# A two-layer decoder on eight cores: each core finishes only its own 128 tokens, three layer norms take their root from GpSimd, and the products of zeros are placed anew

## The chip, the cores and the metric

The kernel runs on the eight cores of one Trainium2 chip. A core has five engines with queues of their own: TensorE (PE, matrix products into PSUM; PEld is its weight load), VectorE (DVE), ScalarE (ACT, functions from tables that have to be loaded), GpSimd (POOL) and SyncE (SP, which issues the DMAs). The queues are in order; an instruction that waits for a semaphore holds back everything behind it on its engine. The metric is the device time of the slowest core, in microseconds; smaller is better.

## The reference, cut to what matters

`x` is (2, 512, 128) in float32, the context (2, 77, 128). Six stages follow each other, each adding to `x`:

```python
x = x + L0_attn(layernorm(x))         # window of 32, 16 heads of 8, rotary, RMS norm of heads, pair mix
x = x + L0_xattn(layernorm(x), ctx)   # cross attention, 16 heads
x = x + L0_ffn(layernorm(x))          # 128 -> 512, gelu -> 128
x = x + L1_attn(layernorm(x))         # linear attention with silu, causal, a gate and a norm inside
x = x + L1_xattn(layernorm(x), ctx)   # cross attention with a key mask
x = x + L1_ffn(layernorm(x))
def layernorm(x): return (x - mean(x)) / sqrt(var(x) + 1e-5)
def L1_ffn(x):                        # x is now (2, 512, 128)
    base = x @ W_base + b_base
    h = relu(x @ W_enc[n] + b_enc[n])                       # eight experts n, 32 wide
    losses[n] = mean((h @ W_dec[n] + b_dec[n] - x) ** 2)    # over the 512 tokens of a row of the batch
    a = connected_idx[argmin(losses)]                       # one expert for the whole row
    mid = relu(x @ W_down[a] + b_down[a])                   # 64 wide
    return base + mid @ W_up[a] + b_up[a]
```

The choice of the expert needs all 512 tokens of a row. What comes after the choice is independent for each token.

## The kernel before, in words

Cores 0 to 3 all compute row 0 of the batch, cores 4 to 7 all compute row 1, each the whole row from the first instruction to the store; of each four, one core's output is used. No core talks to another. Within a core the 512 tokens are two halves (`b` = 0, 1) of 256, and each half is two blocks of 128 tokens (`NC` = 2): tokens on partitions in `X[b]` (128 x 2 x 128), features on partitions in `xnT[b]` (128 x 256) after the transposes of `transpose_xn`. The program of each engine is an explicit list of calls at the end of its block, written out by hand; semaphores carry the order between engines. The two halves are interleaved in these lists, so that one half's products stand in the other's waits.

A layer norm (`rsqrt_ln`, lines 412 to 421, and `normalise`, L724) is: statistics on DVE (L716, L719), the reciprocal root on ACT as `exp(-0.5 ln(var + eps))` (L418, L421), the scaling on DVE (L724), transposes on PE (L1145), a copy from PSUM on ACT (L431 or L428). `Ln` and `Exp` lie in one table set, gelu and silu in two others, and the list of ACT loads them by hand (L405, L408, L411). In the first FFN this alternates: gelu tables, gelu of half 0, logarithm tables, root of half 1, gelu tables, gelu of half 1, logarithm tables, roots of both halves for the next norm, silu tables.

PE's list of that stage is `ffn_hidden(0)`, `cross_output(1, 0)`, `cross_setup(1)` (keys and values of the second cross attention, L1270 to L1286, behind a wait for the last gelu of half 0), `transpose_xn(1, LN_F0)`, `ffn_output(0)`, `ffn_hidden(1)`, `ffn_output(1)`.

The last FFN: `encoder_bias` and `encoders` (L1466, L1472), the encoded tokens copied by ACT (L560), `gram` (L1490) on PE, which accumulates over both halves what the losses need, `loss_terms` and `weigh_gram` (L936 to L950) on DVE, `losses` (L1499, L1502) on PE, and `choose` (L977 to L988) on DVE, which ends in `chosen`, a 0/1 row over the eight experts. Then the weights of the chosen expert are summed out of all eight: `choose_down` multiplies `w_down` (128 x 512) by `chosen` and reduces it (L992 to L998), `choose_up` does so with `w_up` (65 x 1024, L1002 and L1007), of which GpSimd multiplies one half (L396). With them PE runs `adapter_down` (L1508), ACT the relu (`middle`, L567), PE `adapter_up` (L1516), DVE adds into `X` for each half (L729), and SP stores both halves (L324, 128 KB each). `base` (L1478) runs in between. The bias rows of four stages are added to `X` by GpSimd (`add_bias`, L360).

`keep_warm(bank, n)` (L1133) issues `n` products of zeros (128 x 128 by 128 x 512 in bf16) into a bank that nobody reads at that time; 82 of them stand in PE's list, 14 at the very start. They wait for nothing but their place in the list.

Of the kernel before, what the change touches and what calls it, by code (L numbers as in the profile page):

```python
# [27 lines left out]
NCORES = 8  # L28
P = 128
# [24 lines left out]
NE, EH, ER = 8, 32, 64  # L54
GR = 2 * P + 1
# [7 lines left out]
def part(r):  # L63
# [12 lines left out]
              of_expert=NE // 2, number=NE, falling=NE)  # L76
# [14 lines left out]
def decoder_kernel(nc, d, out):  # L91
    with ExitStack() as ctx:
# [21 lines left out]
        def w(key, name):  # L114
# [11 lines left out]
        eps = sb("eps", [P, 3])  # L126
        ones = sb("ones", [P, P])
# [3 lines left out]
        b_downT = sb("b_downT", [ER, NE])  # L131
# [3 lines left out]
        routes = sb("routes", [P, NE, NE])  # L135
# [13 lines left out]
        rstd = sbs("rstd", [P, NC])  # L149
        oT = sbs("oT", [P, T])  # L150
# [57 lines left out]
        chosen = sb("chosen", [P, NE])  # L208
        route_t = sb("route_t", [P, NE, NE])
        w_down_t = win_exp[0][:, 0, :].rearrange("p (r n) -> p r n", n=NE)  # L210
        w_down_s = sb("w_down_s", [P, ER])
        b_down_t = sb("b_down_t", [ER, NE])
        b_down_s = sb("b_down_s", [ER, 1])
        w_up = sb("w_up", [ER + 1, P, NE])
        w_up_t = win_exp[1][0:ER + 1, 0:2, :].rearrange("p g k -> p (g k)").rearrange("p (e n) -> p e n", n=NE)
        w_up_s = sb("w_up_s", [ER + 1, P])
        mid = sbs("mid", [ER + 1, T])
# [4 lines left out]
        tables_in, rows_in, small_in, ctx_in, w_up_in = (sem(n) for n in  # L222
            ("tables_in", "rows_in", "small_in", "ctx_in", "w_up_in"))
        SMALL = 16 * 6

        eps_set, ones_set, zeros_set = sem("eps_set"), sem("ones_set"), sem("zeros_set")
        pad_zero = sem("pad_zero")
        v_room, mid_one, x_one, shift_set, stack_set = (sems(n) for n in
            ("v_room", "mid_one", "x_one", "shift_set", "stack_set"))
# [30 lines left out]
        enc_ps, enc_done, xsq_done, gram_done, down_ps, mid_done = (sems(n) for n in  # L260
            ("enc_ps", "enc_done", "xsq_done", "gram_done", "down_ps", "mid_done"))
        expert_ps, gram_w_done, loss_step, loss_ps, picked, up_part = (sem(n) for n in
            ("expert_ps", "gram_w_done", "loss_step", "loss_ps", "picked", "up_part"))
        GRAM_W = 9
        CHOSEN, DOWN_W, DOWN_B, UP_W = 5, 8, 9, 11
# [12 lines left out]
        HALVES = range(NB)  # L278
        FIRST, LAST = (0, 1), (2, 3)
# [12 lines left out]
        def state_count(b, n):  # L292

            return n + b

# [7 lines left out]
        def _(sp):  # L303
# [12 lines left out]
            sp.dma_start(b_downT[:, :], d["b_downT"]).then_inc(small_in, 16)  # L316
# [4 lines left out]
            sp.dma_start(w_up[:, :, :], d["w_up"]).then_inc(w_up_in, 16)  # L321
            for b in HALVES:
                sp.wait_ge(x_new[b], 6)
                sp.dma_start(out[T * b:T * (b + 1)].rearrange("(c p) e -> p c e", p=P), X[b][:, :, :]).then_inc(stored, 16)  # L324
            sp.wait_ge(stored, 16 * NB)
# [4 lines left out]
        def _(pool):  # L330
            pool.memset(zeros[:, :], 0.0).then_inc(zeros_set, 1)  # L331
            for i, value in enumerate((1e-5, 1e-6, 4e-5)):
                pool.memset(eps[:, i:i + 1], value).then_inc(eps_set, 1)
            pool.memset(xnT_row[:, 0:WIN], 0.0).then_inc(pad_zero, 1)
            pool.memset(kT_row[:, 0:WIN], 0.0).then_inc(pad_zero, 1)
            pool.memset(ones[:, :], 1.0).then_inc(ones_set, 1)
# [66 lines left out]
        def _(act):  # L403
# [9 lines left out]
            def rsqrt_ln(b, ln):  # L413

                if (b, ln) == (0, LN_ATT0):
                    act.wait_ge(eps_set, 3)
# [274 lines left out]
            square_x(1)  # L691
            copy_xnT(1, LN_F1)
            encode(1)
            middle(0)
            middle(1)


# [1130 lines left out]
```

## Time and profile before

Three runs took 148.08 to 148.43 us, median 148.33. The profiled execution itself took 148.28 us; its span, from the first to the last instruction of the slowest core, is 146.5 us, so 1.8 us lie around it.

| engine | busy us | share of the span | instructions |
|---|---|---|---|
| PE | 131.3 | 90% | 1362 |
| PEld | 89.2 | 61% | 1362 |
| DVE | 92.3 | 63% | 266 |
| ACT | 77.9 | 53% | 177 |
| POOL | 19.5 | 13% | 51 |

The chain that ended last, followed back from the last instruction, is 67% PE, 12% DVE, 11% ACT, 4% DMA. Busy time of PE is modelled and holds pipelined and zero products, so 90% doesn't say that PE is at its peak. In the rows, `L1150` is line 1150 of the kernel, `out<-in` are the program's names, `x8` the count of instructions merged into the row; a time in square brackets is the engine's idle time before it and whom it waited for. A float32 product is two instructions in the rows (x2).

### The profile page before, as it was taken

To read this page: it belongs to the slowest core of one execution; us is meant where nothing else is said; L and a number is where in the kernel's file an instruction comes from. 1 tells how busy PE (TensorE), PEld (TensorE's weight loads), DVE (VectorE), ACT (ScalarE), POOL (GpSimd) and SP (SyncE) were. 2 spreads that over 40 slices of the span, in tenths; PEclk is the share of its full clock that TensorE was granted. 3 is DMA by queue.
4 is the path that set the end of the run, shared out by engine and by line. 5 is a ranking of instruction groups with operands and counts; after the bars stand their busy time and mean duration, and the time that the engine had idled before them with its cause. 6 is when DMAs were issued, how large, how long until landed. Compare 5 with 4: busy or idle time off the path is not lost.

```text
span 146.5 us, 3373 instructions; the slowest of 8 cores (144.8 to 146.5 us)
## 1 busy us (share of the span) xinstructions
PE 131.3 (90%) x1362; PEld 89.2 (61%) x1362; DVE 92.3 (63%) x266; ACT 77.9 (53%) x177; POOL 19.5 (13%) x51
## 2 busy tenths in 40 slices
PE   6689999989889999999898989998979999998872
PEld 2257775947665756779676647785637656476541
DVE  1507989393895965546685866547996815430882
ACT  3235428259617878888757770115429788441020
POOL 8400000001005100101000553001010000110210
PEclk9999999999999999999999999999999999999997
DMA  3899994000000000000000000000000000000002
GB/s 73 199 307 296 150 358 131 4 0 4 2 0 4 0 0 0 4 0 0 0 0 0 4 2 4 4 0 4 0 0 0 0 4 0 0 0 0 4 4 72
DMA packets 2738, 6.00 MB, mean 41 GB/s; under 512 B 464, under 2 KB 1633, under 8 KB 2594
## 3 DMA queue, kind: packets, MB, share of 16 engines
q1 hardware_dynamic: 2722, 5.78, 14.5%
q8 instruction: 11, 0.18, 0.5%
q14 instruction: 5, 0.04, 0.1%
HBM read 5.52 MB, written 0.26 MB: 39 GB/s over the span
## 4 chain that ended last, share of the span: by engine, by line
PE 67%; DVE 12%; ACT 11%; DMA 4%; issue 3%; SPq 1%; DVEq 0%; ACTq 0%
PE bank L1150 11%; PE bank L1322 5%; PE bank L1133 5%; DMA pack_a<-in_pack_a 4%; PE bank L1343 4%; PE bank L1145 3%; PE bank L1331 3%; PE bank L1300 3%; PE bank L1434 3%; PE bank L1490 3%; PE bank L1213 3%; PE bank L1154 2%; ACT oT_raw L514 2%; DVE shift L848 2%; ACT L408 2%
## 5 line engine op out<-in xcount | busy, mean ns | idle before, releaser
L1133 PE MATMUL bank<-zeros 128*128 128x512 bf16 x82 | 23.9, 405 | 1.3 <-POOL zeros L331 1.3
L360 POOL TENSOR_TENSOR X<-X,rows 128x256 f32<-128x256 f32 x8 | 5.8, 725 | 93.0 <-DVE xn L724 74.7
L418 ACT ACTIVATE lnv<-mv,eps 128x2 f32<-128x2 f32 x14 | 4.1, 296 | 19.8 <-DVE mv L719 19.8
L1133 PEld LDWEIGHTS bank<-zeros 128*128 128x128 bf16 x82 | 8.1, 107 | 9.1 <-issue 3.0
L848 DVE TENSOR_REDUCE shift<-bank 128x4 f32<-128x308 f32 x32 | 12.9, 469 | 1.1 <-PE bank L1300 1.0
L729 DVE TENSOR_TENSOR X<-X,bank 128x256 f32<-128x256 f32 x12 | 5.0, 420 | 9.0 <-PE bank L1154 6.8
L1322 PE MATMUL bank<-q_stack,k_stack 100*103 100x256 f32 (+1 forms) x48 | 10.4, 318 | 0.0
L839 DVE SCALAR_TENSOR_TENSOR q_stack<-bank,pack_b,q_stack 32x256 fp32r<-32x256 f32 x16 | 7.1, 476 | 4.5 <-ACT q_stack L489 4.5
L1322 PEld LDWEIGHTS bank<-q_stack,k_stack 100*103 100x103 f32 (+1 forms) x48 | 6.6, 168 | 3.9 <-ACT probs L502 1.7
L1150 PE MATMUL bank<-xnT_row,pack_b 128*128 128x256 f32 x32 | 7.9, 388 | 1.2 <-ACT xnT_row L431 0.9
L724 DVE TENSOR_SCALAR xn<-X,mv,rstd 128x128 f32<-128x128 f32 x20 | 6.1, 345 | 4.0 <-ACT rstd L421 3.9
L502 ACT ACTIVATE probs<-bank,mask_col 103x512 f32<-103x512 f32 (+1 forms) x12 | 7.8, 684 | 1.4 <-PE bank L1322 1.3
L1300 PE MATMUL bank<-k_stack,q_stack 128*128 128x308 f32 x32 | 8.3, 351 | 0.0
L716 DVE BATCH_NORM_STATS2 stats<-X 128x6 f32<-128x128 f32 x24 | 5.8, 285 | 3.5 <-DMA X<-in_x 3.2
L1145 PE MATMUL bank<-pack_a,xn 128*128 128x128 f32 x24 | 5.8, 308 | 2.3 <-DMA pack_a<-in_pack_a 1.8
L1150 PEld LDWEIGHTS bank<-xnT_row,pack_b 128*128 128x128 f32 x32 | 5.8, 189 | 3.0 <-issue 2.3
L489 ACT ACTIVATE q_stack<-bank,pack_b 128x256 fp32r<-128x256 f32 x16 | 7.1, 475 | 0.7 <-PE bank L1150 0.6
L502 ACT ACTIVATE probs<-bank 103x512 f32<-103x512 f32 (+1 forms) x12 | 6.6, 593 | 1.3 <-PE bank L1322 1.1
L431 ACT ACTIVATE xnT_row<-bank 128x256 f32<-128x256 f32 x10 | 3.8, 384 | 6.1 <-PE bank L1145 5.9
L1343 PE MATMUL bank<-probs,pack_b 103*32 103x256 f32 (+1 forms) x96 | 7.1, 386 | 0.0
L1331 PE MATMUL bank<-probs,vx 103*32 103x256 f32 (+1 forms) x96 | 6.8, 383 | 0.0
L779 DVE TENSOR_REDUCE shift_b<-bank 128x8 bf16<-128x512 f32 x8 | 5.0, 682 | 2.6 <-PE bank L1213 2.6
(202 smaller groups left out, 274.5 us busy)
## 6 DMA issues: line engine op xcount, KB each, us to landing
pack_b<-in_pack_b SPq DMA_DIRECT2D x1, 1272.5 KB, 12.2
pack_e<-in_pack_e SPq DMA_DIRECT2D x1, 782.0 KB, 14.6
pack_a<-in_pack_a SPq DMA_DIRECT2D x1, 709.5 KB, 7.9
pack_c<-in_pack_c SPq DMA_DIRECT2D x1, 514.0 KB, 11.7
pack_d<-in_pack_d SPq DMA_DIRECT2D x1, 481.0 KB, 12.3
pack_a<-in_pack_a SPq DMA_DIRECT2D x1, 400.0 KB, 6.3
pack_m<-in_pack_m SPq DMA_DIRECT2D x1, 328.0 KB, 8.3
w_up<-in_w_up SPq DMA_DIRECT2D x1, 260.0 KB
```

What stands on the lines that cost most here:

```text
L489: act.activation(q_stack[b][:, g, :], bank[b][g][:, 0:T], ACT.Identity, bias=w("b", f"bq{l}")[:, g:g + 1]).then_inc(q_high[b], 1)
L502: act.activation(probs[b][0:hi - lo, 2 * p:2 * p + 2, :], halves(bank[b][1 + p % 2])[0:hi - lo], ACT.Exp, bias=mask_col[0:hi - lo, p // 2: ...
L724: dve.tensor_scalar(norm_target(b, ln, c), norm_source(b, ln)[:, c, :], mv[b][:, c, 0:1], rstd[b][:, c:c + 1], ALU.subtract, ALU.mult).the ...
L839: dve.scalar_tensor_tensor(q_stack[b][low, g, :], bank[b][g][low, 0:T], w("b", f"bq{l}")[low, g:g + 1], q_stack[b][low, g, :].bitcast(F32) ...
L848: dve.tensor_reduce(shift[b][:, c, g, 0:GH], bank[b][g][:, 0:GK].rearrange("p (h k) -> p h k", k=S2), AX.X, ALU.max).then_inc(xa_max[b], 1)
L1133: pe.matmul(target[:, :], zeros[:, 0:P], zeros[:, :], start=True, stop=True)
L1145: mm = pe.transpose(bank[b][0][:, tok(c)], norm_target(b, ln, c), ident)
L1150: return pe.matmul(target, weights, xnT[b][:, NOW], start=True, stop=True)
L1300: pe.matmul(bank[b][g][:, 0:GK], q_stack[b][:, g, tok(c)], k_stack[l][:, g, :, :], start=True, stop=True).then_inc(xa_ps[b], 1)
L1322: mm = pe.matmul(halves(bank[b][1 + p % 2])[0:hi - lo, n, :], k_stack[l][0:STACK, g, :, :].rearrange("p h s -> p (h s)")[:, lo:hi], q_stac ...
L1331: mm = pe.matmul(bank[b][3][WIN * g:WIN * (g + 1), 0:T], vx[l][0:hi - lo, r, g, :], probs[b][0:hi - lo, NG * r + g, :], start=(r == 0), st ...
L1343: mm = pe.matmul(bank[b][0][WIN * g:WIN * (g + 1), 0:T], w("b", "same_head")[0:hi - lo, WIN * r:WIN * (r + 1)], probs[b][0:hi - lo, NG * r ...
```

## The change: what it does

Three things, in one diff.

First, after `choose` each core works on one block of 128 tokens, its own. A new input `own` (128 x 4) has a 1 for that block. GpSimd multiplies `X` and `xnT` of both halves by it and adds the four blocks up (`own_tokens`, `own_features`, `sum_own`), into `x_own` and `xT_own`, and adds the bias to `x_own`; the `add_bias` of that stage is gone. PE multiplies `xT_own` with the down weights of all eight experts, two to a product (`own_down`), and with `w_base`, both ahead of `losses`. ACT takes the four relus, all before the choice is known. `choose` gives `chosen` as four columns (two experts each, 64 partitions apiece) and one for the bias; the four blocks of `mid` are multiplied by them, two on DVE and two on ACT; five products add up in one bank (`own_up`), one DVE instruction adds them to `x_own`, and one DMA stores 64 KB. The summing of weights (`choose_down`, `choose_up`, L396) is gone, and so is the DMA of `w_up`; `w_up` and `b_down` are now columns of `pack_e`.

Second, three layer norms (half 1 ahead of the first FFN, both halves behind it) take `(var + eps) ** -0.5` on GpSimd (`power_ln`), and three table loads of ACT go.

Third, PE's list has 71 products of zeros in place of 82, at other places.

```diff
+            def power_ln(b, ln):
+                pool.wait_ge(stats_done[b], 2 * NC * (ln + 1))
+                pool.tensor_scalar(var[b][:, :], mv[b][:, :, 1], 1e-5, None, ALU.add).then_inc(var_eps[b], 1)
+                pool.wait_ge(constants_set, HALF_SET)
+                pool.wait_ge(var_eps[b], powers(b, ln))
+                pool.tensor_tensor(rstd[b][:, :], var[b][:, :], minus_half[:, :], ALU.pow).then_inc(rstd_pow[b], 1)
...
-            add_bias(1, LN_F0)
+            add_bias(1, LN_F0, (0,))
+            power_ln(1, LN_F0)
+            add_bias(1, LN_F0, (1,))
+            power_ln(0, LN_ATT1)
+            power_ln(1, LN_ATT1)
...
-            add_bias(3, LN_F1)
...
-            pool.tensor_tensor(w_up_t[:, 0:P // 2, :], w_up[:, 0:P // 2, :],
...
+            def own_tokens(b):
+                pool.wait_ge(x_new[b], ADDED[LN_F1])
+                pool.tensor_tensor(own_parts[b][:, :, :], X[b][:, :, :],
+                                   own[:, NC * b:NC * (b + 1)].unsqueeze(2).broadcast_to([P, NC, P]), ALU.mult
...
+            own_tokens(0)
+            own_features(0)
+            own_tokens(1)
+            own_features(1)
+            sum_own(ownT_parts, xT_own, own_xT, 2)
+            sum_own(own_parts, x_own, own_x, 1)
+            pool.wait_ge(own_x, 2)
+            pool.tensor_tensor(x_own[:, :], x_own[:, :], rows[:, 3, :], ALU.add).then_inc(own_x, 1)
...
             gelu(0, LAST)
-            log_exp_tables()
-            rsqrt_ln(1, LN_F0)
             cross_keys(1)
             copy_xnT(1, LN_F0)
-            gelu_tables()
             gelu(1, FIRST)
             gelu(1, LAST)
-            log_exp_tables()
-            rsqrt_ln(0, LN_ATT1)
-            rsqrt_ln(1, LN_ATT1)
...
+            def middle():
+                act.wait_ge(down_ps, 1)
+                for j in range(NPE):
+                    act.activation(mid[:, j, :], bank[1][2][:, tok(j)], ACT.Relu, bias=w("e", "b_down")[:, j:j + 1]
...
+            def own_up():
+                pe.wait_ge(picked, CHOSEN)
+                pe.matmul(bank[0][3][:, 0:P], chosen[0:NE, NPE:NPE + 1].broadcast_to([NE, P]), b_up[:, :],
+                          start=False, stop=False, skip_group_check=True)
+                for j in range(NPE):
...
+                    mm = pe.matmul(bank[0][3][:, 0:P], mid_s[:, j, :], w("e", "w_up")[:, tok(j)], start=False, stop=True,
...
-            keep_warm(bank[0][0], 1)
             window_values(0)
...
+            keep_warm(bank[0][0], 2)
             cross_sums(1, 0, 1)
...
             cross_output(1, 0)
+            keep_warm(bank[1][0], 5)
             cross_setup(1)
...
             gram(1)
+            own_down()
+            own_base()
             losses()
-            keep_warm(bank[0][0], 11)
-            base(0)
-            adapter_down(0)
-            adapter_down(1)
-            keep_warm(bank[0][0], 1)
-            base(1)
-            adapter_up(0)
-            adapter_up(1)
+            keep_warm(bank[0][0], 3)
+            own_up()
```

## Rows read from the trace of the kernel before

**Rows 1.** Spans and granted clock of the cores: the slowest.
```profile
core 7: 146.5 us, clock 0.994
```

**Rows 2.** Timeline of the tail: start, us, engine, line, operation, tiles, count.
```profile
130.39 0.38 ACT L428 ACTIVATE xnT_row<-bank 128x256 f32<-128x256 f32 x1
...
135.19 0.28 PE L1499 MATMUL bank<-loss_bias,ones 128*128 128x8 f32 x2
...
136.02 0.73 PE L1502 MATMUL bank<-pack_e,loss_gram 128*128 128x4 f32 x4 [0.55 <-DVE loss_gram L950]
...
137.74 0.22 DVE L988 TENSOR_REDUCE chosen<-route_t 128x8 f32<-128x64 f32 x1
...
138.13 1.68 POOL L396 TENSOR_TENSOR win_exp<-w_up,chosen 65x512 f32<-65x512 f32 x1 [8.36 <-DVE chosen L988]
138.60 1.22 DVE L994 TENSOR_TENSOR b_down_t<-b_downT,chosen 64x8 f32<-64x8 f32 x1
...
142.49 1.13 PE L1516 MATMUL bank<-w_up_s,mid 65*128 65x128 f32 x8 [0.17 <-DVE w_up_s L1007]
143.28 0.86 DVE L729 TENSOR_TENSOR X<-X,bank 128x256 f32<-128x256 f32 x2 [0.94 <-PE bank L1516]
```

**Rows 3.** Timeline elsewhere: 128 x 128 operations on DVE and ACT.
```profile
13.84 0.28 DVE L738 TENSOR_SCALAR mix_blocks<-pack_a 128x128 f32<-128x128 f32 x1
...
15.71 0.28 ACT L441 ACTIVATE wo_mix<-bank 128x128 f32<-128x128 f32 x1 [1.19 <-PE bank L1176]
...
75.09 0.28 DVE L919 TENSOR_TENSOR gram_w<-bank,pack_e 128x128 f32<-128x128 f32 x1
```

**Rows 4.** Timeline of the first FFN.
```profile
58.05 0.64 PE L1343 MATMUL bank<-probs,pack_b 103*32 103x256 f32 x8
...
59.74 0.38 ACT L507 ACTIVATE den_rT<-bank 128x256 f32<-128x256 f32 x1 [0.26 <-PE bank L1343]
...
62.76 0.61 PE L1154 MATMUL bank<-pack_b,oT 128*128 128x128 f32 x4
...
63.60 0.87 PE L1270 MATMUL bank<-ctxT,pack_b 128*96 128x77 f32 x8 [0.24 <-ACT oT_raw L514]
...
65.33 0.60 DVE L724 TENSOR_SCALAR xn<-X,mv,rstd 128x128 f32<-128x128 f32 x2 [0.64 <-ACT rstd L421]
...
66.11 0.38 PE L1145 MATMUL bank<-pack_a,xn 128*128 128x128 f32 x2
...
67.68 1.28 ACT L408 ACT_TABLE_LOAD   x1
...
68.12 1.89 PE L1150 MATMUL bank<-xnT_row,pack_c 128*128 128x256 f32 x8
...
70.59 2.05 PE L1361 MATMUL bank<-pack_c,oT_raw 128*128 128x128 f32 x16 [0.58 <-ACT oT_raw L514]
```

**Rows 5.** Timeline of the norm behind the first FFN.
```profile
73.73 0.25 DVE L719 BATCH_NORM_AGGREGATE mv<-stats 128x2 f32<-128x6 f32 x2
73.89 1.29 DVE L724 TENSOR_SCALAR xn<-X,mv,rstd 128x128 f32<-128x128 f32 x4
...
74.33 0.20 ACT L421 ACTIVATE rstd<-lnv 128x2 f32<-128x2 f32 x1
```

**Rows 6.** POOL's groups by line and shape: count, busy us, mean ns.
```profile
L360 POOL TENSOR_TENSOR X<-X,rows 128x256 f32<-128x256 f32 x8 | 5.8, 725 | 93.0 <-DVE xn L724 74.7 <-DVE hx L724 18.3
...
L388 POOL TENSOR_TENSOR state<-state 128x128 f32<-128x128 f32 x6 | 2.7, 455 | 2.2 <-DVE state L890 1.9
```

**Rows 7.** One tile's instructions (conn), min/median/max ns, first and last start.
```profile
L960 DVE TENSOR_SCALAR conn_wrap<-conn x1: 722/722/722, 58.8 to 58.8; 128x8 f32<-128x8 f32 x1
...
L964 DVE TENSOR_SCALAR conn<-conn x1: 171/171/171, 59.8 to 59.8; 128x8 f32<-128x8 f32 x1
```

**Rows 8.** Chain of waits: one product of zeros, start and us.
```profile
25.36 0.22 PE bank L1133
```

**Rows 9.** Busy time by stretch; behind the instruction counts the granted clock.
```profile
144.00:145.00 1.00, 0.00 (x0) 0.00 (x0) 0.14 (x1) 0.00 (x0) 0.00 (x0) 0.85 0.36 110
```

More of the change, by code:

```diff
@@ L75 @@
 PACK_E = dict(w_base=P, w_enc=NE * EH, w_down=NE * ER, b_dec=NE, w_dec=2 * P, w_decT=2 * P, same_expert=P,
-              of_expert=NE // 2, number=NE, falling=NE)
+              of_expert=NE // 2, number=NPICK, falling=NE, w_up=NPE * P, b_down=NPE)
 KEYS = 2 * WIN
@@ L130, in decoder_kernel @@
         b_enc = sb("b_enc", [1, NE * EH])
-        b_downT = sb("b_downT", [ER, NE])
+        b_up = sb("b_up", [NE, P])
+        own = sb("own", [P, NB * NC])
         conn_i = sb("conn_i", [P, NE], I32)
@@ L294, in state_count, with powers @@
             return n + b
+        def powers(b, ln):
+            return sum(1 for other in BY_POWER[b] if other <= ln)
         def norm_target(b, ln, c):
@@ L562, in encode, with pick_middle @@
                                    ).then_inc(enc_done[b], 1)
[L564 to L568 removed]
+            def middle():
+                act.wait_ge(down_ps, 1)
+                for j in range(NPE):
+                    act.activation(mid[:, j, :], bank[1][2][:, tok(j)], ACT.Relu, bias=w("e", "b_down")[:, j:j + 1]
+                                   ).then_inc(mid_done, 1)
+            def pick_middle():
+                act.wait_ge(mid_done, NPE)
+                act.wait_ge(picked, CHOSEN)
+                for j in (2, 3):
+                    act.activation(mid_s[:, j, :], mid[:, j, :], ACT.Copy, scale=chosen[:, j:j + 1]
+                                   ).then_inc(mid_picked_act, 1)
             log_exp_tables()
@@ L693, in _ @@
             encode(1)
-            middle(0)
-            middle(1)
+            middle()
+            pick_middle()
         @block.vector
@@ L1474, in encoders, with own_down, own_base @@
                 mm.then_inc(enc_ps[b], 1)
-            def base(b):
-                for c in range(NC):
-                    pe.matmul(bank[b][3][:, tok(c)], xnT[b][:, WIN + P * c:WIN + P * (c + 1)], w("e", "w_base"),
-                              start=(c == 0), stop=False, skip_group_check=True)
+            def own_down():
+                pe.wait_ge(own_xT, 2)
+                for j in range(NPE):
+                    mm = pe.matmul(bank[1][2][:, tok(j)], w("e", "w_down")[:, tok(j)], xT_own[:, :], start=True, stop=True)
+                mm.then_inc(down_ps, 1)
+            def own_base():
+                pe.wait_ge(own_xT, 2)
+                pe.matmul(bank[0][3][:, 0:P], xT_own[:, :], w("e", "w_base"), start=True, stop=False, skip_group_check=True)
             def gram(b):
```

238 lines of the change are left out of this document (119 added, 119 removed).

## The prediction

> **What bounds the kernel now.** I read the cores first: the slowest spans 146.5 us [rows 1], and all eight do the same work, so its trace speaks for all. The busy table gives no engine as the bound by itself, and the chain of waits says why: it runs mostly through PE, in the order written out in PE's list, and leaves it where a norm, a table load or the choice of the expert holds PE up. So I read the chain stage by stage, with the timeline beside it, and asked at each edit whether PE stands still there or not. The reader is to see two different places. In the tail [rows 2] the chain leaves PE for good: `losses` ends at 136.02 + 0.73 = 136.75, `chosen` at 137.74 + 0.22 = 137.96, and then 6.2 us go by on sums of weights and two full halves until the last add ends at 143.28 + 0.86 = 144.14. In the first FFN [rows 4] it is the reverse: PE goes from one group of products to the next and waits 0.24 us ahead of L1270 and 0.58 us ahead of L1361, so what is put between costs its own length.
>
> **The change, part by part.** The sum is made against the profiled execution, 148.28 us (span 146.5 and 1.78 around it); the median of the runs shown, 148.33, is 0.05 above.
>
> *The tail after the choice.* `own_down` and `own_base` are 5 products of 128 x 128 in float32, 10 instructions, and stand ahead of `losses`. L1361 does 16 of this form in 2.05 [rows 4], 0.13 each, so they take 1.3 us from 135.19, where `losses` starts now [rows 2]. At 136.45 both loss vectors are there, so the L1502 products no longer wait for each other; I take 0.55 us of delay for `choose` (0.2 if the gap of 0.55 ahead of L1502 hides more, 0.75 if nothing). `choose` itself stays 1.2 us, on 40 elements rather than 64. `chosen` then comes at 137.96 + 0.55 = 138.5. ACT's four relus (0.28 each [rows 3], 1.1 together) start when `own_down` is done, at 136.3, and are ready at 137.5, hidden. After `chosen`, DVE and ACT scale two blocks each side by side, 2 x 0.28 and 0.1 to wake: 138.5 + 0.66 = 139.2. The last of the products by `w_up` needs 0.15 to start and 0.4 to end; the DVE add over 128 x 128 is 0.28 like L919 [rows 3], with 0.1 ahead of it. The add ends at 140.1 in place of 144.14: 4.05 us gained. The rest, 146.5 - 144.14 = 2.36 us for issue, landing and end, I leave: one store of 64 KB in place of the last of two of 128 KB may take up to 0.4 off. Tail: -4.1.
>
> Selecting the own tokens costs GpSimd four instructions of 0.73 (the shape of L360), two sums of 0.73 and three of 0.46 (the shape of L388) [rows 6]. The last that has to wait is `own_features(1)`, behind the copy that ends at 130.39 + 0.38 [rows 2]; then 0.73 + 0.73 + 0.46 give `xT_own` at 132.7 to 133.0, 2.2 us before PE asks for it at 135.2. The x sums end before 135, and the last add needs them at 139.7. Nothing there, unless these instructions slow DVE (below). The `add_bias` and L396 that go were hidden or are counted above.
>
> *Products of zeros.* One costs 0.22 us where PE doesn't wait [rows 8]. Two stand newly ahead of `cross_sums(1, 0, 1)`, at 58.05, behind products that follow each other; the sum L1343 there feeds the ACT logarithm at 59.74 [rows 4], the table load and the gelus: +0.4. Five stand newly between `cross_output(1, 0)` (62.76 + 0.61) and `cross_setup(1)` at 63.60 [rows 4]. They need 1.1; the wait of 0.24 takes a part, since the gelus that it waits for move with the 0.4, and the last product's issue lies some 0.1 before its modelled end: +0.75. One less ahead of `window_values(0)`, at 25.36 [rows 8]: -0.15. I went through every other place in the same way; products there stand in a wait of PE that is as long as they are, or one goes for one that comes. I take +0.1 for these, from -0.2 to +0.6 (three products more or less than I saw).
>
> *Three table loads of 1.28 us.* Only the one at 67.68 lies near the chain [rows 4]: it ends at 68.96 and holds the gelus of half 1 back. But their inputs come from L1150, which ends at 68.12 + 1.89 = 70.01, and the fourth gelu takes 0.4 behind it: 70.5, where L1361 starts at 70.59 now. So the load goes and PE is late next. I count 0. The other two are covered by PE's work of the same time.
>
> *The power on GpSimd.* The path now: the aggregate ends at 73.73 + 0.25 = 73.98, the scaling of half 1 begins 0.6 before 73.89 + 1.29 = 75.18, at 74.58 [rows 5]: 0.6 us with `Ln` and `Exp` in it. After: wait 0.1, add 0.2, wait 0.05, power p, 0.1 to DVE, so 0.45 + p. No row shows a power. Below: the two sizes of rows 6 give 2.1 ns an element, and the line through them is at 0.19 us for 2 elements; p can hardly be less. Above: 1.68 us, the longest instruction that GpSimd runs (L396, [rows 2]). The shape is far nearer to the first; I take p = 0.25, so +0.1. For half 1 of the norm ahead of the FFN there is room: its scaling (65.33) serves the transposes at 66.11 [rows 4], which come 1.15 later than now by the products above. For half 0 of the norm behind it, DVE is at the other half's statistics.
>
> DVE scales half 0 just when GpSimd takes the power of half 1. The trace shows what such a meeting can do: L960, on 128 x 8, took 0.72 us, its sibling L964 0.17 [rows 7], and L960 ran beside an L360 of 0.73; L994, on 64 x 8, took 1.22 and ended when L396 ended, at 138.13 + 1.68 [rows 2]. If GpSimd is held in the same way through both scalings of half 0, to 74.5, the norm takes 0.45 more rather than 0.1. I take +0.25, between the two. In the tail the same meeting can hit `loss_terms`, which have 3 us to spare. The Trainium skill ("SBUF — State Buffer", Who interferes with whom) says that the two share a pair of SBUF ports which one of them holds for a whole instruction; L994 agrees with it, and by that rule taken strictly the time would be 0.2 above the sum that follows.
>
> *Sum:* -4.1 + 0.4 + 0.75 - 0.15 + 0.1 + 0.25 = -2.75; 148.28 - 2.75 = 145.5 us.
>
> **The rivals.** *The products cost nothing.* For it: they replace waits elsewhere in the list, and my gap of 0.24 rests on one timeline. Against: with the loads gone no other engine ends later than PE between 58 and 70. Then 1.35 fall away: 144.2, and with the shorter store 143.8.
>
> *The clock.* 15 zero products stand around the last FFN now, 8 after, and 8 in one row around 43 us become 4. The granted clock is full until 144 and 0.85 between 144 and 145 [rows 9], after PE's last product at 143.6. That shows it falling only once PE is quite empty. If it fell to 1.2 GHz for two microseconds of products in the middle, these would take two more: 147.5.
>
> *The power is dear* (the other side). If GpSimd works each power through a long routine, the norm ahead of the FFN uses up its room (0.45 + p against some 1.5 us, so p up to 1.05) and the one behind it pays from 0.4 on: 2p - 1.45 more than forecast. Slower than before needs 3.1 of that, p of 2.3 us; at 2.6 it would be 149.3. For it: no row shows the operation, and its two instructions wait for each other. Against: it must exceed the longest row of GpSimd by a third, on two elements. The Trainium skill ("GPSIMD Engine Reference", Instruction dispatch) tells of some 6 us at the first call of a freshly loaded routine; paid once ahead of the FFN, less the room of 1.0, the estimate by that page would be 150.5. In this trace the first L360 is as long as the rest (mean 0.725 over eight), which doesn't bear it out for an add.
>
> *The change doesn't do what it says* would be a tail in which GpSimd's selection is late. It has 2.2 us of room; it would have to run at twice the time of rows 6 to matter.
>
> **How the numbers follow.** Forecast 0.72, within 143.9 to 146.6 (tail -3.9 to -4.6, products +0.4 to +1.8, norm 0 to +0.5); products free 0.13; clock 0.06; dear power 0.07; the rest 0.02. At p = 1.68, the upper bound, the time would be 147.4, which is also about what the clock gives; the lower end is free products with the shorter store, 143.8, and a little for the delay of `choose`. So 143.7 to 147.4. No change, within 0.2% (0.3 us, what a measurement here can tell), lies only at the far edge of two cases: 0.02. Slower: the dear power, 0.07. Faster: 0.91.
>
> **What would show it.** In the changed profile: from `chosen` to the end of the last DVE add 1.6 us, not 6.2; the first product of `losses` 1.3 us behind the end of `gram`; L1270 of half 0's FFN starting about 1.1 later than its 63.60, with zero products right before it and no wait; ffn_output(1) behind the last gelu by a like amount; a power row of 0.2 to 0.3 us, and 0.6 to 1.0 us between the last aggregate and the scaling. The forecast is wrong if the power row is over 1 us, if L1270 isn't later, or if PE's clock is below 1 before the last product.

## The result and the profile after

The changed kernel takes 146.38 us (median of 4 runs, 145.85 to 146.87); the kernel before ran beside it at 148.26 us (4 runs, 148.08 to 148.43). The ratio is 0.9873, with a 95% interval of 0.9829 to 0.9916. The forecast was 145.5 us in a range of 143.7 to 147.4. A later set of runs of the same, unaltered kernel has its median at 145.69 us (`e0_again` below), so the distance from the forecast is between 0.2 and 0.9 us; what makes it vary is a finding of its own. Medians, ranges and ratios leave out the slow executions, in which a die ran at a lowered clock or which lie over 1.5% above the kernel's fastest.

One figure in the account ahead of the prediction has to be read with care: the profile of after counts 85 products of zeros, and the one of before 82. The 71 are those besides the 14 at the start; beside them stand 68 before.

The profiled execution of after took 146.73 us. Its slowest core is core 1; of the view of the cores:

```profile
core 1: 144.6 us, clock 0.999
core 2: 143.3 us, clock 1.000
```

The tail of core 1 in the timeline (start, us, engine, line, operation, tiles, shapes, count; in brackets the idle time before it and what ended it) answers to [rows 2]:

```profile
133.35 0.45 POOL L432 TENSOR_TENSOR xT_own<-ownT_parts 128x128 f32<-128x128 f32 x1
...
136.04 1.05 PE L1516 MATMUL bank<-xT_own,pack_e 128*128 128x128 f32 x8
...
136.73 0.42 DVE L999 CUSTOM_DVE_ANT_0 win_exp<-bank,gram_w 128x257 f32<-128x257 f32 x1
...
136.93 0.39 PE L1521 MATMUL bank<-pack_e,xT_own 128*128 128x128 f32 x2
...
137.08 0.08 DVE L999 DVE_READ_ACCUMULATOR2_ANT loss_gram<- 128x1 f32 x1
...
137.15 0.29 PE L1541 MATMUL bank<-loss_bias,ones 128*128 128x8 f32 x2
...
137.29 0.59 PE L1544 MATMUL bank<-pack_e,loss_gram 128*128 128x4 f32 x4
...
138.85 0.20 DVE L1037 TENSOR_REDUCE chosen<-route_t 128x5 f32<-128x40 f32 x1
139.15 0.69 ACT L619 ACTIVATE mid_s<-mid,chosen 128x128 f32<-128x128 f32 x2 [0.87 <-DVE chosen L1037]
139.16 0.48 DVE L1043 TENSOR_SCALAR mid_s<-mid,chosen 128x128 f32<-128x128 f32 x2
...
139.58 1.16 PE L1558 MATMUL bank<-pack_e,mid_s 128*128 128x128 f32 x8
140.85 0.29 DVE L1049 TENSOR_TENSOR x_own<-x_own,bank 128x128 f32<-128x128 f32 x1 [1.21 <-PE bank L1558]
141.16 0.35 SPq L335 DMA_DIRECT2D out<-x_own  x1
```

`chosen` ends at 139.05 and the last add at 141.14: 2.09 us, where there were 6.2. `xT_own` is ready at 133.80, 2.2 us before PE asks for it. L1516 is `own_down`, L1521 `own_base`, L1541 and L1544 are `losses`.

The first FFN in the chain of waits (start, us, what) answers to [rows 4] and to the norm of [rows 5]:

```profile
57.46 0.45 PE bank L1169 x2
...
63.08 1.08 PE bank L1169 x5
64.16 0.66 PE bank L1306 x8
...
69.10 1.78 ACT oT_raw L558 x4
...
70.92 2.06 PE bank L1397 x16
...
74.06 0.26 DVE mv L765 x2
...
74.39 0.23 POOL var L369
...
74.76 0.72 POOL rstd L372
...
75.50 0.36 DVE xn L773
```

Both groups of zero products stand in the chain with their full length, and between the last aggregate (`mv`, up to 74.32) and the scaling that begins at 75.50 there are now 1.18 us. Half 0 of the norm is scaled at 74.22, so half 1, which has the power in its way, decides. GpSimd's groups by line and shape (count, busy us, mean ns), beside [rows 6]:

```profile
L409 POOL TENSOR_TENSOR state<-state 128x128 f32<-128x128 f32 x6 | 2.7, 455 | 2.0 <-DVE state L939 1.7
L372 POOL TENSOR_TENSOR rstd<-var,minus_half 128x2 f32<-128x2 f32 x3 | 2.1, 712 | 0.4
...
L369 POOL TENSOR_SCALAR var<-mv 128x2 f32<-128x2 f32 x3 | 0.7, 218 | 11.9 <-DVE mv L765 11.9
```

A power of two elements a lane takes 0.71 us, as long as an add of 256 of them, and the add of a constant on the same two elements 0.22.

**A ruler.** The cores start their work at different times, since `pack_a` lands at different times. From the start of the first transposes to the end of the last add, however, the cores of a profile agree within 0.15 us, unless the clock falls on one of them (three cores in all profiles) or an early core waits for a later load (one core). I call this stretch the body. The first transposes of before (core 7) and of after (core 1) in the timeline, the first row from before, the second from after:

```profile
8.03 0.66 PE L1145 MATMUL bank<-pack_a,xn 128*128 128x128 f32 x4 [1.84 <-DMA pack_a<-in_pack_a]
```

```profile
7.38 0.65 PE L1181 MATMUL bank<-pack_a,xn 128*128 128x128 f32 x4 [1.35 <-DMA pack_a<-in_pack_a]
```

Before, the body is 144.14 - 8.03 = 136.11 us, and after it is 141.14 - 7.38 = 133.76: 2.35 less. The rest of the profiled execution: this core began 0.65 earlier, what follows the last add took 3.46 us in place of 2.36 (that is the store, below), and 2.13 us lie around the span in place of 1.78. Together -0.65 - 2.35 + 1.10 + 0.35 = -1.55, and 148.28 - 146.73 is 1.55.

### The profile page after: what moved, and what is told of

Its sections match the earlier page's. It is cut to its first block, busy times and chain, and to the rows that moved or that the text cites. A ratio compares the mean times of both kernels' runs of the same rounds, so it can differ in the third digit from the quotient of the medians.

```text
span 144.6 us, 3381 instructions; the slowest of 8 cores (142.4 to 144.6 us)
## 1 busy us (share of the span) xinstructions
PE 129.5 (90%) x1365; PEld 88.9 (61%) x1365; DVE 89.0 (62%) x261; ACT 73.8 (51%) x172; POOL 23.6 (16%) x62
## 3 DMA queue, kind: packets, MB, share of 16 engines
q1 hardware_dynamic: 2324, 5.59, 12.5%
## 4 chain that ended last, share of the span: by engine, by line
PE 72%; DVE 13%; ACT 5%; DMA 4%; issue 3%; POOL 1%; SPq 1%; DVEq 0%; POOLq 0%
PE bank L1186 12%; PE bank L1169 5%; PE bank L1358 5%; PE bank L1379 4%; PE bank L1367 4%; DMA pack_a<-in_pack_a 4%; PE bank L1181 3%; PE bank L1470 3%; PE bank L1190 3%; PE bank L1249 3%; PE bank L1532 3%; PE bank L1397 3%; PE bank L1264 3%; PE bank L1336 2%; DVE shift L897 2%
## 5 line engine op out<-in xcount | busy, mean ns | idle before, releaser
L1169 PE MATMUL bank<-zeros 128*128 128x512 bf16 x85 | 25.6, 402 | 1.3 <-POOL eps L344 1.3
L377 POOL TENSOR_TENSOR X<-X,rows 128x256 f32<-128x256 f32 x6 | 4.4, 726 | 69.2 <-DVE xn L773 69.2
L462 ACT ACTIVATE lnv<-mv,eps 128x2 f32<-128x2 f32 x11 | 3.3, 296 | 18.6 <-DVE mv L765 18.6
L778 DVE TENSOR_TENSOR X<-X,bank 128x256 f32<-128x256 f32 x10 | 4.2, 421 | 8.1 <-PE bank L1190 6.9
L1336 PE MATMUL bank<-k_stack,q_stack 128*128 128x308 f32 x32 | 7.5, 343 | 0.0
L1181 PEld LDWEIGHTS bank<-pack_a,xn 128*128 128x128 f32 x24 | 3.1, 140 | 6.4 <-DVE xn L773 3.3
```

The costliest lines, as they stand in the source:

```text
L1169: pe.matmul(target[:, :], zeros[:, 0:P], zeros[:, :], start=True, stop=True)
L1181: mm = pe.transpose(bank[b][0][:, tok(c)], norm_target(b, ln, c), ident)
L1336: pe.matmul(bank[b][g][:, 0:GK], q_stack[b][:, g, tok(c)], k_stack[l][:, g, :, :], start=True, stop=True).then_inc(xa_ps[b], 1)
```

## The experiments

All medians stand against a kernel before of 148.11 to 148.28 us, measured beside them; the twelve experiments ran on three chips, and a ratio is to the kernel before on the same chip. The body is read from the timelines of each kernel's profile as above; it tells 0.1 us where the times, with the loads and the store in them, do not. "New order" is the list of products and zero products on PE that the change brings, ahead of the tail.

| kernel | order on PE | power on GpSimd | tail | median us | ratio (95% interval) | body us |
|---|---|---|---|---|---|---|
| before | old | none | old | 148.11 to 148.28 | 1 | 136.1 |
| after (`e0_again`) | new | F0 half 1, ATT1 | new | 145.69 | 0.9827 (0.9814 to 0.9840) | 133.76 |
| `e4_tail_alone` | old | none | new | 143.89 | 0.9711 (0.9699 to 0.9724) | 132.25 |
| `e8_old_order` | old | F0 half 1, ATT1 | new | 145.22 | 0.9801 (0.9785 to 0.9817) | 133.15 |
| `e5_all_roots_act` | new | none | new | 145.54 | 0.9845 (0.9807 to 0.9883) | 133.26 |
| `e2_root_on_act` | new | F0 half 1 | new | 145.61 | 0.9809 (0.9792 to 0.9826) | 133.24 |
| `e1_no_seven` | new, less seven | F0 half 1, ATT1 | new | 145.53 | 0.9837 (0.9793 to 0.9882) | 133.15 |
| `e3_both` | new, less seven | F0 half 1 | new | 144.40 | 0.9748 (0.9730 to 0.9767) | 132.64 |
| `e6_no_bias_product` | new | F0 half 1, ATT1 | less a product | 146.13 | 0.9865 (0.9847 to 0.9883) | 133.73 |
| `e7_base_late` | as `e3_both` | F0 half 1 | base late | 144.29 | 0.9746 (0.9722 to 0.9770) | 132.41 |
| `e9_two_put_back` | new, two more | F0 half 1, ATT1 | new | 145.60 | 0.9854 (0.9816 to 0.9892) | 133.75 |
| `e10_two_left_out` | old, two less | none | new | 144.19 | 0.9744 (0.9721 to 0.9767) | 132.25 |
| `e11_tail_base_late` | old | none | base late | 144.71 | 0.9757 (0.9732 to 0.9782) | 132.05 |

My theory at the start was that of the prediction with two sizes corrected: the tail wins about 4, the seven products and the power give back some 1.7. The rival was that something else on the way, the other moves in the list or the changed loads, gives back as much.

**The seven products and the power, one at a time.** First the kernel unaltered:

> The changed kernel unaltered, beside its variants on the same chip. Both theories: 1.3% below the kernel before, 146.4 us, as measured first; the store of some one core may land in 3.1 us instead of 1.5 in a run, which moves single runs by up to 1.5 us.

Measured 145.69 us. Then without the seven products:

```diff
-            keep_warm(bank[0][0], 2)
             cross_sums(1, 0, 1)
...
             cross_output(1, 0)
-            keep_warm(bank[1][0], 5)
             cross_setup(1)
```

> Without the two products of zeros ahead of cross_sums(1, 0, 1) and the five ahead of cross_setup(1). Theory (PE has no wait there, they stand on the path): 0.45 + 0.6 = 1.0 us faster than the changed kernel, 145.3; ffn_output(1) starts 1.0 us earlier, measured from the first transpose. Rival 1 (they lie in waits): no change, 146.4, and idle time shows ahead of cross_setup(1). Rival 2 (they hold the clock): a granted clock below 1 between 58 and 75 us and a time above 146.4.

Measured 145.53 us, with runs from 144.97 to 147.02; the body falls by 0.61, to 133.15, where the theory had 1.0; the experiments further down show what hides the rest. Then with the root of both halves of the norm behind the FFN back on ScalarE, with its table load:

```diff
-        BY_POWER = ((LN_ATT1,), (LN_F0, LN_ATT1))
+        BY_POWER = ((), (LN_F0,))
...
             gelu(1, LAST)
+            log_exp_tables()
+            rsqrt_ln(0, LN_ATT1)
+            rsqrt_ln(1, LN_ATT1)
```

> The two roots of the norm behind the first FFN back on ScalarE (one table load and four small instructions more there); GpSimd keeps the one ahead of the FFN. Theory (the power of half 1 stands on the path, and the table load is hidden behind ffn_output(1)): 0.6 us faster than the changed kernel, 145.8; from the last aggregate to the scaling of half 1 0.6 us instead of 1.2. Rival (the table load comes to stand on the path, or the norm isn't on it): no change or slower, 146.4 or above.

Measured 145.61 us; the body falls by 0.52, to 133.24. And both edits together:

> Both of these edits together. Theory (two separate pieces of one path, so they add): 1.6 us faster than the changed kernel, 144.8. Rival (what one gives back the other hides): not more than the larger of the two, 145.3.

Measured 144.40 us; the body falls by 1.12, to 132.64, which is the sum of the two, 0.61 + 0.52. The times of the first two do not show their half microsecond, because single runs of these kernels scatter by 2 us; only `e3_both` is clear of `e0_again`.

**The tail alone.** The old order and all roots on ScalarE, with the new tail:

```diff
-        BY_POWER = ((LN_ATT1,), (LN_F0, LN_ATT1))
+        BY_POWER = ((), ())
...
             transpose_xn(1, LN_ATT0)
+            keep_warm(bank[0][1], 2)
             project_heads(0, LN_ATT0, 'a')
...
             cross_output(1, 0)
-            keep_warm(bank[1][0], 5)
             cross_setup(1)
...
             gram(1)
             own_down()
             own_base()
             losses()
             keep_warm(bank[0][0], 3)
             own_up()
```

> The kernel before with the new tail alone: all roots on ScalarE with its table loads as before, and PE's list with the products of zeros as before up to gram(1), from there own_down, own_base, losses, three products, own_up. Theory (the tail is worth 3.0 us to the end of the last add and 0.4 at the store, the rest of the change gave some 1.2 back): 144.9, 2.3% below the kernel before. Rival (the tail is worth no more than the whole change, the rest nothing): 146.4.

Measured 143.89 us, five runs between 143.87 and 144.24: the fastest kernel of this case, 4.4 us below before and 1.8 below after. It lies 1.0 below its theory, which had the tail with its store at 3.4. The whole gain of the change is in its tail, and the other two parts only take from it. Then all roots on ScalarE under the new order:

```diff
-        BY_POWER = ((LN_ATT1,), (LN_F0, LN_ATT1))
+        BY_POWER = ((), ())
...
             gelu(0, LAST)
+            log_exp_tables()
+            rsqrt_ln(1, LN_F0)
```

> The changed kernel with all roots on ScalarE as before, so three table loads more, and nothing on GpSimd. Theory (the loads are hidden behind PE's products, only the power of half 1 behind the FFN costs): 0.6 us faster than the changed kernel, 145.8, the same as with two roots on ScalarE. Rival (the loads are on the path again, 1.28 us each): 146.4 plus up to 0.7.

Measured 145.54 us, with runs up to 147.13; `e2_root_on_act` had 145.61. Its body, 133.26, is that of `e2_root_on_act` too: the power in half 1 of the norm ahead of the FFN and the table load that goes with it make no difference there.

**The order and the power apart.** The new tail and the powers under the old order, which is the diff of `e4_tail_alone` without its first two lines:

> The changed kernel with the kernel before's order on TensorE up to the tail; the three roots stay powers on GpSimd. Beside e4 it adds the powers alone, beside e0 it takes away the moved products alone. Theory: the power costs the 0.60 us that the norm behind the FFN grew by, so 143.89 + 0.60 = 144.5 us, and the products' order the rest, 145.78 - 144.5 = 1.3 us; the runs lie within 0.5 us of each other, as in e4. Rival 1: the power meets a wait that the moved products made (both delay the same norm): 143.9 to 144.1. Rival 2: most of what was given back is the power's: 145 or more.

Measured 145.22 us, 145.16 to 145.31. That is 1.3 above `e4_tail_alone`, where the theory had 0.6, and 0.2 above the 145 from which the second rival (mostly the power) was to hold. The body shares it out otherwise: 0.90 of it is inside, and the rest lies mostly around the span (2.0 to 2.5 us in the runs of `e8_old_order`, 1.7 to 2.2 in those of `e4_tail_alone`). Against `e4_tail_alone` (132.25) the powers alone cost 0.90, the new order alone 1.01 (`e5_all_roots_act`), but both together 1.51 (after), so 0.4 of the two is one and the same delay. It shows in the starts of four groups, read from the timelines of core 0, in us from the first transposes:

| kernel | `cross_setup(1)` | scaling ahead of the FFN, half 1 | its transposes | scaling behind the FFN | next norm | body |
|---|---|---|---|---|---|---|
| before | 55.57 | 57.31 | 58.08 | 65.87 | 87.30 | 136.1 |
| `e4_tail_alone` | 55.55 | 57.28 | 58.06 | 65.85 | 87.27 | 132.25 |
| `e8_old_order` | 55.58 | 57.89 | 58.29 | 66.26 | 88.21 | 133.15 |
| `e2_root_on_act` | 56.63 | 58.26 | 59.09 | 66.85 | 88.15 | 133.24 |
| `e5_all_roots_act` | 56.61 | 57.68 | 59.07 | 66.85 | 88.15 | 133.26 |
| after | 56.62 | 58.26 | 59.09 | 66.85 | 88.66 | 133.76 |

Under the old order the power makes half 1's scaling late enough for PE to wait for it; the rows of `e8_old_order`, core 0, with the half ahead of the FFN:

```profile
63.98 0.25 DVE L765 BATCH_NORM_AGGREGATE mv<-stats 128x2 f32<-128x6 f32 x2
64.31 0.22 POOL L369 TENSOR_SCALAR var<-mv 128x2 f32<-128x2 f32 x1 [5.30 <-DVE mv L765]
64.68 0.72 POOL L372 TENSOR_TENSOR rstd<-var,minus_half 128x2 f32<-128x2 f32 x1
65.44 0.60 DVE L773 TENSOR_SCALAR xn<-X,mv,rstd 128x128 f32<-128x128 f32 x2 [1.22 <-POOL rstd L372]
...
65.84 0.40 PEld L1181 LDWEIGHTS bank<-pack_a,xn 128*128 128x128 f32 x2 [0.23 <-DVE xn L773]
65.84 0.59 PE L1181 MATMUL bank<-pack_a,xn 128*128 128x128 f32 x2
```

Under the new order the five products hold PE up for longer than that, and the same power is free; the rows of after, core 1:

```profile
64.87 0.72 POOL L372 TENSOR_TENSOR rstd<-var,minus_half 128x2 f32<-128x2 f32 x1
65.62 0.60 DVE L773 TENSOR_SCALAR xn<-X,mv,rstd 128x128 f32<-128x128 f32 x2 [1.21 <-POOL rstd L372]
...
66.46 0.38 PE L1181 MATMUL bank<-pack_a,xn 128*128 128x128 f32 x2
```

The bracket is the thing to see: above, PE's weight load stands idle for 0.23 us until DVE has scaled the first block, and the two transposes take 0.59 in place of 0.38, as they wait for the second block too: together the 0.4. Below, no bracket stands, and they take 0.38. The costs are therefore 1.0 for the seven products, 0.5 for the powers behind the FFN, and 0.4 for the power ahead of it wherever the products aren't there. The other moves of zero products cost nothing in sum: `e1_no_seven`, the new order without the seven, has the body of `e8_old_order`, the old order.

**Inside the tail.** The bias product of `own_up` left out, so that the output lacks the expert's up bias:

```diff
-                pe.matmul(bank[0][3][:, 0:P], chosen[0:NE, NPE:NPE + 1].broadcast_to([NE, P]), b_up[:, :],
-                          start=False, stop=False, skip_group_check=True)
```

> The changed kernel without the product of chosen by b_up at the head of own_up, so the chosen expert's up bias is left out of the output. Theory (after the choice PE's five products one behind the other are the bound, not the scaling of the blocks): chosen to the end of the last add 1.75 us instead of 2.1, 0.35 us off the time. Rival (the scaled blocks are the bound, as the prediction had it): 2.1 us as now.

The chain of waits of after had led me to count the bias product's 0.45 us in the 2.09. Without it, `chosen` to the last add takes 2.06 us: it was worth 0.02, and the rival held. (The time, 146.13, didn't fall: 2.2 to 2.9 us lie around the span in these runs, which nothing here explains.) The chain of `e6_no_bias_product`, core 5, shows what decides:

```profile
139.44 0.21 DVE chosen L1037
...
139.74 0.30 DVE mid_s L1043
...
140.18 1.14 PE bank L1556 x8
...
141.41 0.29 DVE x_own L1049
```

PE cannot begin before the first scaled block, 0.54 us after `chosen`, and then the four products by `w_up` follow one another for 1.14. The bias product lies beside the scaling.

Then `own_base` behind `losses`, once on `e3_both` and once on `e4_tail_alone`:

```diff
-            own_base()
             losses()
+            own_base()
```

> Both edits of the third run, and own_base behind losses instead of ahead of it, so that it runs beside choose. Theory (losses ends last for choose and waits for PE): 0.2 us below the third run, 144.6, choose begins 0.2 us earlier after gram(1). Rival (weigh_gram on VectorE ends last): no change, 144.8.

> e4 with own_base behind losses on TensorE instead of ahead of it. Theory: the products that choose waits for start about 0.1 us earlier, but the weighing of the gram on VectorE ends almost as late, so 0 to -0.15 us: 143.75 to 143.9 us. Rival 1: the whole own_base, 0.2 us or more, comes off: 143.6. Rival 2: own_base now stands in TensorE's sequence ahead of own_up, and own_up starts later: over 144.1 us.

Measured 144.29 and 144.71 us. The bodies fall by 0.23 and 0.20, the whole `own_base`, so the theory of `e7_base_late` held, and the rival of `e11_tail_base_late` that took all of it off was right about the work. But in the profile of `e11_tail_base_late` the store of one core takes 1.2 us longer than the others', and four of its five runs lie at 144.6 to 144.9 with the fifth at 143.80. By work it is the best version; in time `e4_tail_alone` is.

**The scatter.** Before stays within 148.0 to 148.6 us, and after reaches from 145.5 to 146.9. Two things were found. The first is a store that lands late. DMA traffic of after, core 1 and then core 2, from 141 to 145 us in slices of 0.1 us (q8 is the queue of the instructions, with its packets, MB and share of 16 engines):

```profile
GB/s 0 0 0 0 0 0 0 0 164 20 210 266 92 26 0 0 0 0 0 0 5 5 10 10 10 0 0 0 0 0 0 0 0 0 0 0 0 0 0 0
...
q8 instruction: 1, 0.02, 2.0%
```

```profile
GB/s 0 0 0 0 0 0 0 0 0 0 0 0 148 338 154 15 0 0 0 0 0 0 0 0 0 0 0 0 0 0 0 0 0 0 164 0 0 0 0 0
```

In each row the lone 164 is the fetch of some 16 KB of instructions. On core 2 it comes 2 us behind the store. On core 1 it comes 0.1 us ahead of it, and the store's last 4 KB (5 + 5 + 10 + 10 + 10 GB/s of 0.1 us each) arrive 0.7 us behind all the others. 4 KB is the share of one of 16 DMA engines in 64 KB. The packet of the fetch runs from 141.82 to 143.10 us, and the first late packet of the store lands at 143.16, right behind it. SP's waits say the same (us in total, times, longest), core 1 first, then core 2:

```profile
SPq L94 <- DMA out<-x_own: 2.7, 1, 2.7
```

```profile
SPq L94 <- DMA out<-x_own: 1.2, 1, 1.2
```

From the end of SP's issue to the end of the span are 3.1 us on core 1 and 1.6 on the seven others. Over the profiles of after and of the twelve experiments, 8 of 104 cores have a store of 2.6 to 3.1 us; on all eight a fetch of 16 KB begins 0.1 to 0.3 us ahead of the store's first packet. On the other 96, whose store takes 1.6 us, any such fetch begins 2 us or more behind that packet or 1.6 us or more ahead of it. Before, the fetch of 16 KB stands 6 to 7 us ahead of the last add's end on every core, and what follows the last issue takes 1.8 to 2.1.

The second is the clock. The windows of `e2_root_on_act`, core 1 (us, busy time and count of PE, PEld, DVE, ACT, POOL; then the granted clock, the DMA share, GB/s):

```profile
8.00:9.00 1.00, 0.62 (x4) 0.42 (x4) 0.00 (x0) 0.14 (x1) 0.00 (x0) 1.00 0.85 281
9.00:10.00 1.00, 0.65 (x3) 0.56 (x3) 0.00 (x0) 0.24 (x1) 0.00 (x0) 0.64 0.98 329
10.00:11.00 1.00, 1.00 (x4) 0.82 (x3) 0.00 (x0) 0.00 (x0) 0.00 (x0) 0.50 1.00 327
11.00:12.00 1.00, 1.00 (x4) 0.81 (x3) 0.00 (x0) 0.53 (x2) 0.00 (x0) 0.50 1.05 358
```

Half of full speed is 1.2 GHz. In the timelines of PE, core 1 above and core 0 of the same execution:

```profile
8.38 0.65 PE L1182 MATMUL bank<-pack_a,xn 128*128 128x128 f32 x4 [1.65 <-DMA pack_a<-in_pack_a]
9.38 3.59 PE L1187 MATMUL bank<-xnT_row,pack_a 128*128 128x256 f32 x8 [0.35 <-ACT xnT_row L473]
```

```profile
8.33 1.97 PE L1187 MATMUL bank<-xnT_row,pack_a 128*128 128x256 f32 x8 [0.35 <-ACT xnT_row L473]
```

Eight products take 3.59 us in place of 1.97, and the core's span is 145.3 us where the others have 142.0 to 143.0. Ahead of it PE waited 1.65 us for a late `pack_a`, worked 0.65, and waited 0.35 again. In the kernel before, with a wait of 1.84 us (the row of the ruler above), two products of zeros fill that last gap, and the clock holds. But the waits alone don't lower it: core 7 of `e5_all_roots_act`, which lacks the two products as well, waited longer and kept its clock.

```profile
8.06 0.66 PE L1184 MATMUL bank<-pack_a,xn 128*128 128x128 f32 x4 [2.20 <-DMA pack_a<-in_pack_a]
...
9.06 1.97 PE L1189 MATMUL bank<-xnT_row,pack_a 128*128 128x256 f32 x8 [0.35 <-ACT xnT_row L472]
```

The same fall stands in `e7_base_late`, core 2, 3 us behind the place of the five products that this kernel leaves out, where PE had not waited longer than 0.23 us since 62.3:

```profile
66.00:67.00 1.00, 1.00 (x6) 0.91 (x6) 0.50 (x2) 1.00 (x6) 0.72 (x1) 0.60 0.00 0
67.00:68.00 1.00, 1.00 (x6) 1.00 (x6) 0.90 (x3) 0.17 (x1) 0.00 (x0) 0.50 0.00 0
```

There it costs its core 1.6 us of body. So I tested the two products at the start from both sides. Put back into after:

```diff
             transpose_xn(1, LN_ATT0)
+            keep_warm(bank[0][1], 2)
             project_heads(0, LN_ATT0, 'a')
```

> The changed kernel with the two products of zeros put back ahead of the first project_heads(0), where the kernel before had them. Theory: there TensorE waits anyway, so the fastest runs stay at 145.5 us; but the engine does not idle ahead of 9 us, so no core shows a granted clock near 0.5 between 9 and 12 us, and no run lies over 146.2 us with one core at a mean clock below 0.994 and 1.5 us longer than the rest. Rival: the long runs have another cause (the store, the loads): one or two of five runs still at 146.5 to 147 us.

And taken out of `e4_tail_alone`:

```diff
             transpose_xn(1, LN_ATT0)
-            keep_warm(bank[0][1], 2)
             project_heads(0, LN_ATT0, 'a')
```

> e4 (the tail alone, everything else as in the kernel before) without the two products of zeros ahead of the first project_heads(0). Theory: the fastest runs as e4, 143.9 us, but in one or two of five runs some core has a mean granted clock of 0.984 to 0.993 and is 1.5 to 2 us longer, so single runs at 145 to 146 us; a core that shows it has a granted clock near 0.5 between 9 and 12 us. Rival: the clock does not hang on these two: all runs within 143.8 to 144.3 us.

`e9_two_put_back` (145.60 us) has no core at a lowered clock in its profile, and the body is the same as after's, so the two cost nothing; but one run at 147.27 remains, and in its profile it is the store, late on four cores. The rival holds for the scatter of that kernel. `e10_two_left_out` (144.09 to 144.85 us) has no run with a mean clock under 0.994 on any core: it doesn't show that the fall hangs on these two. The two cores on which the clock fell at 9 us, this one and core 4 of `e0_again`, are those on which the first transposes began latest, at 8.38 and 8.39 us; at 8.18, in `e10_two_left_out` and behind a wait of 2.13 us, the clock held, so the lateness may count, and the length of the wait doesn't decide.

The means of all executions say a little more. On the cores whose profiles show the fall the mean clock is 0.984 to 0.988. Exactly one core under 0.99 stands in 7 of 47 executions of kernels with the new order (three of them of `e1_no_seven`, which lacks the two and the five) and in 1 of 54 of kernels with the old one; that one, at 150.27 us, is of the kernel before itself. So the new order goes with the fall more often, the two products alone were not shown to be the reason, and the old order doesn't exclude it. What settles that fall is left open.

## Why the prediction came out as it did

Term by term, against the body (136.11 to 133.76):

- *From `chosen` to the last add: forecast 6.2 to 1.6; measured 2.08.* This step was mis-sized by 0.5 (1.6 forecast, 2.08 measured). I let the scaling hide all but the last of the four products by `w_up`, and counted 0.55 behind it. In fact the scaling of the first block is what they wait for, and all four then stand one behind the other, 1.14 us. The term that I read as 0.15 + 0.4 is the four products' queue.
- *The delay of `choose` by the own products: forecast 0.55 (0.2 to 0.75); measured 0.2 to 0.3.* The own products take 1.3 us, as said, but more of it is hidden: the weighing of the gram on DVE ends at 137.16 in after, so most of `own_down` lies beside it; what is left is `own_base`, as `e7_base_late` and `e11_tail_base_late` show by taking it off. The two misses together make the tail: forecast -4.05 for it, measured -3.86 (136.11 to 132.25 in `e4_tail_alone`). They half cancelled.
- *The seven products: forecast +0.4 and +0.75; measured 0.45 in the chain for the two, and 1.05 at `cross_setup(1)` for both, of which 1.0 reaches the end.* Confirmed, in place and nearly in size; the rival by which they cost nothing fell. (Two of the prediction's sums are a tenth or two off without consequence: the terms that this rival lets fall away make 1.25 and not 1.35, and the ends of the three ranges make 144.1 to 146.7.)
- *One product less ahead of `window_values(0)`, -0.15, and the other moves, +0.1: measured 0 for both.* `cross_setup(1)` of `e1_no_seven` starts 55.55 us from the first transposes, as in `e4_tail_alone`, and its body is that of `e8_old_order`.
- *The three table loads: 0.* Confirmed by `e5_all_roots_act` for the one near the chain: gelu and products pace that stretch with or without it.
- *The power: forecast p = 0.25 and the norm +0.25; measured 0.71 and +0.5.* The step that failed is the choice between the two ends: I went by the row nearest in shape ([rows 6], which give 0.19 us for two elements), and the operation, not the shape, decides. The add of a constant on the same tile did take 0.22, as that line had it. Two of the signs named beforehand fail with it: a row of 0.71 and not 0.2 to 0.3, and 1.18 us between aggregate and scaling and not 0.6 to 1.0. The dear power of the rival (over 1 us) did not come. That the first call would cost several microseconds, the estimate from the Trainium skill ("GPSIMD Engine Reference", Instruction dispatch), is not what the trace shows: the first power takes 0.72, the others 0.71. Whether an earlier execution had loaded the routine no trace here tells.
- *Contention between GpSimd and DVE: hidden in the tail, as said for `loss_terms`; absent at the norm, where it was given 0.15.* The row L989 of after, 0.57 us at 132.72, ends with GpSimd's sum of 0.72 at 132.55, and the one after it (L992, 0.50 at 133.33) with the sum of 0.45 at 133.35; before they took 0.23 each. It agrees with the Trainium skill ("SBUF — State Buffer", Who interferes with whom), by which the two share a pair of ports and one waits out the other's instruction. The power itself met no scaling of DVE: half 0 was scaled from 74.22 to 74.79, and the power began at 74.76. GpSimd's add ran beside that scaling, from 74.39, and took its usual 0.22, the scaling 0.57 where half 1's took 0.60. So the 0.5 comes from the power's length and not from such a meeting.
- *The store: forecast -0.4 to 0; measured -0.3 where the fetch stays away (1.6 for 1.9 us), and +1.2 where it doesn't.* This I had not seen at all. It makes the profiled run of the first four, 146.73, long, and so may be what lifts their median above the 145.69 of the later ones; the run at 146.87 has two cores as long, and in which of the other runs the late store sits no profile says.
- *The clock, held at 0.06:* it fell on no core in the profiled run of after, but on one core of the same kernel in the profiled execution of `e0_again` (148.92 us), from 9.1 to 12.5 us, and on single cores of kernels that share its order or leave out more. There it cost 1.5 to 1.7 us of body, near the two that were priced. By the prediction's own sign, a clock below 1 ahead of the last product, this rival came true in single executions; it doesn't set the median.

Summed by what was measured: -4.11 for `chosen` to the add, +0.22 ahead of it, +1.0 for the products and +0.5 for the power make -2.4, and the body shows -2.35. With 0.3 for the store that is 2.65 us off, against the 2.75 forecast, and 145.6 us. The sum takes what lies around the span as before's, 1.7 to 1.9 us; in the runs of after and `e0_again` it is 1.95 to 2.2, and why is not known. That the sums lie so close is also luck: 0.25 too much gain in the tail and 0.25 too little for the power stand against 0.1 too much for the products and a gain of 0.3 in the store that the sum left out.

## What to carry to other kernels

A change that came as one was three: a gain of 4.4 us and two losses that hid each other in part. Measure parts alone, and in both backgrounds, for two delays ahead of one wait cost only the longer one; the bracket behind a row, who waits for whom, says which it is.

Where executions scatter by more than an edit is worth, take a stretch inside the trace between two events that every core has, as here from the first transposes to the last add. It told 0.1 us where medians of five runs told half a microsecond at best.

Where a row of the operation itself is missing, the shape of another operation says little; keep the range wide up to the longest row, and sum a queue behind a first operand as the whole queue.

## What the runs showed of the hardware

- GpSimd's `pow` on 128 x 2 takes 0.71 us, three times an add of a constant on the same tile (0.22). Moved from ScalarE's two instructions, it made the wait from aggregate to scaling 1.2 us instead of 0.6, though it saved a table load of 1.28 us.
- One packet of 16 KB of instructions that begins 0.1 to 0.3 us ahead of a store of 64 KB delays one sixteenth of it: 4 KB come 0.7 us behind the rest in the row above, and the landing takes 2.6 to 3.1 us instead of 1.6, on 8 of 8 such cores. In the kernel before the fetch was 6 to 7 us away on all cores. Why the fetch comes at different times on different cores no run tells.
- The granted clock of TensorE fell to half, 1.2 GHz, on one core of eight while the others, with the same program, kept it: once behind waits of 1.65 and 0.35 us, once where no wait was longer than 0.23. Each time it cost that core some 1.6 us. Other cores kept it behind waits of 2.20 and 0.35 us, so these rows don't tell what lowers it.
- Multiplying 128 x 256 by a broadcast column took GpSimd 0.61 us, and adding two tiles of that size 0.73.
